# A recommendation tower: a reordered first period, and one table's rows gathered by SyncE for three tiles

**Profile.** One profiled execution on the slowest core, in us unless ns is written; L12 is line 12 of the kernel. 1 busy time (PEld: TensorE's weight loads), 2 busy tenths in 40 slices (PEclk: granted clock), 3 DMA queues, 4 the chain that ended last, 5 costly groups with the idle time before them and its releaser, 6 DMA issues.

```text
span 369.3 us, 14161 instructions
## 1 busy us (share of the span) xinstructions
PE 350.6 (95%) x6024; PEld 305.5 (83%) x6024; DVE 245.6 (67%) x1012; ACT 173.4 (47%) x333; POOL 259.2 (70%) x272
## 2 busy tenths in 40 slices
PE   7899989879899999999999999999999999999897
PEld 7677869768789988898888988899888988887686
DVE  5999985861849938597639938399467958350330
ACT  2799973354423543354523634245522635244533
POOL 5878877777777777777777777777777777777100
PEclk9999999989999999999999999999999999999999
DMA  6987722352255224452263422552152521522300
GB/s 227 377 272 190 232 79 55 65 189 53 55 186 149 60 52 109 132 152 59 55 179 89 122 58 55 181 153 57 52 170 74 165 58 52 159 51 53 108 5 2
DMA packets 25215, 42.37 MB, mean 115 GB/s; under 512 B 6072, under 2 KB 14912, under 8 KB 25152
## 3 DMA queue, kind: packets, MB, share of 16 engines
q1 hardware_dynamic: 16560, 24.14, 20.5%
q0 software_dynamic: 8448, 17.32, 18.1%
q10 hardware_dynamic: 144, 0.01, 0.0%
HBM read 41.43 MB, written 0.01 MB: 112 GB/s over the span
## 4 chain that ended last, share of the span: by engine, by line
PE 71%; POOL 16%; issue 6%; ACT 2%; DVE 2%; DMA 2%; DVEq 0%; POOLq 0%
PE lookup_ps L383 29%; POOL rows L357 16%; PE gram_ps L410 11%; PE tower_ps L442 9%; PE tower_ps L450 7%; PE rows_ps L394 5%; PE tower_ps L440 4%; PE tower_ps L457 2%; DVE one_hot L891 1%; DMA ids_all<-in_ids_wide 1%; PE tower_ps L426 1%; ACT features L651 1%; DVE part_lo L880 1%; DMA rows<-in_tbl,index 1%; PE lookup_ps L586 1%
## 5 line engine op out<-in xcount | busy, mean ns | idle before, releaser
L357 POOL DMA_INDIRECT rows<-in_tbl,index x264 | 258.4, 979 | 83.3 <-issue 78.3
L891 DVE TENSOR_SCALAR one_hot<-ids_all,row_number 128x256 fp32r<-128x256 int32 (+1 forms) x547 | 179.3, 398 | 23.1 <-PE lookup_ps L383 19.7
L383 PE MATMUL lookup_ps<-one_hot,part_hi 128*128 128x256 f32 (+1 forms) x562 | 156.2, 311 | 3.9 <-ACT features L644 1.7
L383 PE MATMUL lookup_ps<-one_hot,part_lo 128*128 128x256 f32 (+1 forms) x562 | 149.5, 299 | 0.0
L383 PEld LDWEIGHTS lookup_ps<-one_hot,part_hi 128*128 128x128 f32 x562 | 106.5, 190 | 13.4 <-ACT features L644 4.5
L902 DVE STREAM_TRANSPOSE work<-work 128x32 f32<-128x32 f32 x416 | 54.2, 193 | 89.7 <-ACT work L670 89.2
L383 PEld LDWEIGHTS lookup_ps<-one_hot,part_lo 128*128 128x128 f32 x562 | 106.8, 190 | 3.2
L644 ACT COPY features<-lookup_ps 128x256 f32<-128x256 f32 x56 | 36.7, 668 | 69.7 <-PE lookup_ps L383 69.6
L410 PEld LDWEIGHTS gram_ps<-features 128*26 128x26 f32 x4096 | 43.5, 103 | 21.9 <-issue 15.4
L410 PE MATMUL gram_ps<-features 128*26 128x26 f32 x4096 | 52.7, 191 | 4.7 <-issue 2.4
L394 PE MATMUL rows_ps<-ident,rows 128*128 128x128 f32 x264 | 37.2, 275 | 4.6 <-DMA rows<-in_tbl,index 2.8
(11 more groups left out here) (69 smaller groups left out, 169.1 us busy)
## 6 DMA issues: line engine op xcount, KB each, us to landing
ids_all<-in_ids_rows SPq DMA_DIRECT2D x56, 128.0 KB, 4.2
w1z<-in_w SPq DMA_DIRECT2D x8, 768.0 KB
rows<-in_tbl,index POOLq DMA_INDIRECT x264
ids_all<-in_ids_wide SPq DMA_DIRECT2D x10, 256.0 KB, 6.2
rows<-in_tbl SPq DMA_DIRECT2D x3, 512.0 KB, 8.2
work<-in_tbl SPq DMA_DIRECT2D x2, 640.0 KB, 6.2
dense_t<-in_dense_cols SPq DMA_DIRECT2D x8, 128.0 KB, 6.1
w1z<-in_tbl SPq DMA_DIRECT2D x1, 640.0 KB, 5.7
```

What stands on the lines that cost most here:

```text
L357: nc.gpsimd.indirect_dma_start(rows[:, k % RING, i, :], None, tables[(GATHERED + ONE_HOT[NO - 1:])[n]], bass.IndirectOffsetOnAxis(ap=index ...
L383: mm = nc.tensor.matmul(lookup_columns(k), part[:, c, :], one_hot_of(i), start=(c == 0 and part is part_hi[u]), stop=(c == slices[u] - 1 a ...
L891: nc.vector.tensor_scalar(one_hot_of(i), ids_of(k)[0:ROWS, :], row_number[0:ROWS, int(slices[u] != min(slices)), c:c + 1], None, ALU.is_eq ...
```

**Timings so far.**

| | before |
|---|---|
| median of 3 runs | 372.03 us (370.0 to 373.05) |
| profiled execution | 371.08 us, span 369.3 us |
| PE busy | 350.6 us (95%) |
| PEld busy | 305.5 us (83%) |
| POOL busy | 259.2 us (70%), 264 gathers of 979 ns |
| DVE busy | 245.6 us (67%) |
| ACT busy | 173.4 us (47%) |
| PE busy from 50 to 80 us | 24.54 of 30 us |
| PE busy from 80 to 95 us | 13.65 of 15 us, granted clock 0.91 |
| PE busy from 95 to 320 us | 221.8 of 225 us |

**Computes.**

```python
e = jnp.stack([tbl_0[ids[:, 0]], ..., tbl_25[ids[:, 25]]], axis=1)
combined = jnp.concatenate([dense[:, None, :], e], axis=1)            # 2048 x 27 x 128
interactions = jnp.einsum('bnd,bmd->bnm', combined, combined)
z = jnp.concatenate([dense, interactions[:, _TRIU_I, _TRIU_J]], axis=1)
h = jnp.concatenate([z, dense], axis=1)                               # 2048 x 607
h = jnp.maximum(h @ W_top1 + b_top1, 0.0)                             # 512
h = jnp.maximum(h @ W_top2 + b_top2, 0.0)                             # 256
y = h @ W_top3
```

**Modification.** In the first period the order of TensorE's and ScalarE's steps is new: the steps of tile 1's and tile 2's products, the tower of group 0, the lookups of group 2 and the turned rows of tiles 2 and 3 are placed anew, and the loop over groups begins at group 2. On VectorE, turn_products(1) and make_table(2, 4) change places. For tiles 5, 9 and 13, the last gathered table's rows are no longer fetched by GpSimd: SyncE loads the row numbers into registers, eight at a time, and issues one transfer for each row, between its loads of indices.

```diff
+BY_SYNC = (5, 9, 13)
+SYNC_TABLE = GATHERED[NG - 1]
+CHUNK = 8
+CHUNKS = TILE // CHUNK
+BY_POOL = [n - (q == TGROUPS - 1 and tile in BY_SYNC) for n, (tile, q) in zip(UNIT_TABLES, UNITS)]
...
         rows = sb("rows", [P, RING, 4, D])
+        sync_rows = sb("sync_rows", [P, D])
...
 def load_w1z(job):
-                    sp.wait_ge(gram_done, 4)
+                    sp.wait_ge(gram_done, 3)
...
+            def gather_rows(tile, chunk):
+                j, at = BY_SYNC.index(tile), chunk * CHUNK
+                if chunk == 0 and j:
+                    sp.wait_ge(rows_turned, UNITS.index((BY_SYNC[j - 1], TGROUPS - 1)) + 1)
+                _, found = nc.values_load_multi_w_load_instructions(ids_sync[j:j + 1, at:at + CHUNK], engines=(mybir.EngineType.SP,),
+                                                                    min_val=0, max_val=tables[SYNC_TABLE].shape[0] - 1)
+                for i, row in enumerate(found):
+                    sp.dma_start(sync_rows[at + i:at + i + 1, :], tables[SYNC_TABLE][bass.ds(row, 1), :]).then_inc(sync_rows_landed[j], 16)
...
             for u in range(EARLY):
                 load_ids(NO + u)
+                gather_rows(5, u)
             for group in range(1, GROUPS):
...
                         load_ids(table_at(group + 1, u))
+                        if group == 1:
+                            gather_rows(5, u)
+                        if group == 2 and u < CHUNKS - NO:
+                            gather_rows(5, NO + u)
+                        if group in (3, 5) and 4 <= u < NO - 1:
+                            gather_rows(2 * group + 3, u - 4)
+                        if group in (4, 6) and u < NO - 1:
+                            gather_rows(2 * group + 1, NO - 5 + u)
+                        if group in (4, 6) and u in (0, 1):
+                            gather_rows(2 * group + 1, CHUNKS - 2 + u)
...
 # GpSimd
-                for i in range(UNIT_TABLES[k]):
+                for i in range(BY_POOL[k]):
...
 # TensorE: lookup
-                if group == 2 and u < EARLY:
-                    pe.wait_ge(lookup_copied, NO)
+                if group == 2 and u < PENDING:
+                    pe.wait_ge(lookup_copied, min(NO - 1 + u, NO))
...
 # TensorE: turn_rows
+                if BY_POOL[k] < UNIT_TABLES[k]:
+                    pe.wait_ge(sync_rows_landed[BY_SYNC.index(tile)], TILE * 16)
+                    mm = nc.tensor.transpose(rows_ps[k % 2][:, 3 * P:4 * P], sync_rows[:], ident[:])
...
 # TensorE: order of the first period
+            lookup(2, 0)
             gram(0, 0, 0)
             turn_rows(1, 0)
             turn_rows(1, 1)
             gram(0, 0, 1)
-            lookup(2, 0)
+            lookup(2, 1)
             gram(0, 1, 0)
             turn_rows(1, 2)
             turn_rows(1, 3)
             gram(0, 1, 1)
-            lookup(2, 1)
+            lookup(2, 2)
             gram(1, 0, 0)
-            lookup(2, 2)
+            turn_rows(2, 0)
+            turn_rows(2, 1)
             gram(1, 0, 1)
+            lookup(2, 3)
             gram(1, 1, 0)
-            lookup(2, 3)
             gram(1, 1, 1)
-            (then the loop's steps for group 1, as for the later groups)
+            turn_rows(2, 2)
+            lookup(2, 4)
+            for n in range(ZSLICES):
+                pairs(n, 0)
+            turn_rows(2, 3)
+            layer1(0, 0)
+            gram(2, 0, 0)
+            layer1(1, 0)
+            gram(2, 0, 1)
+            layer1(2, 0)
+            gram(2, 1, 0)
+            layer1(3, 0)
+            gram(2, 1, 1)
+            lookup(2, 5)
+            turn_rows(3, 0)
+            turn_rows(3, 1)
+            layer2(0, 0)
+            lookup(2, 6)
+            layer2(1, 0)
+            lookup(2, 7)
+            layer3(0)
+            turn_rows(3, 2)
+            turn_rows(3, 3)
+            lookup(2, 8)
+            gram(3, 0, 0)
+            gram(3, 0, 1)
+            lookup(2, 9)
+            gram(3, 1, 0)
+            gram(3, 1, 1)
+            for group in range(2, LAST):
...
 # VectorE
             turn_products(0)
             make_table(2, 3)
+            turn_products(1)
             make_table(2, 4)
-            turn_products(1)
             make_table(2, 5)
```

More of the change, by code:

```diff
@@ L44 @@
 EARLY = 4
+PENDING = 4
 WARM = 14
@@ L89, in step_at, with build @@
     return job * NSTEPS + STEPS[kind] + n
-def build(nc, dense_cols, ids_wide, ids_rows, ids_cols, tables, w1, w2, vectors, y):
+def build(nc, dense_cols, ids_wide, ids_rows, ids_cols, ids_sync, tables, w1, w2, vectors, y):
     slices = [tables[f].shape[0] // ROWS for f in ONE_HOT]
@@ L162, in build @@
         rows_landed = [sem(f"rows_landed{i}") for i in range(RING)]
+        sync_rows_landed = [sem(f"sync_rows_landed{j}") for j in range(len(BY_SYNC))]
         w1d_landed = sem("w1d_landed")
@@ L232, in rows_due @@
         def rows_due(k):
-            return 16 * sum(UNIT_TABLES[k % RING:k + 1:RING])
+            return 16 * sum(BY_POOL[k % RING:k + 1:RING])
         by_scalar = [first_slice[u] + c for u in range(NO) for c in range(slices[u] - SCALAR_SLICES[u], slices[u])]
@@ L477, in _ @@
             gram(0, 1, 1)
-            lookup(2, 1)
+            lookup(2, 2)
             gram(1, 0, 0)
-            lookup(2, 2)
+            turn_rows(2, 0)
+            turn_rows(2, 1)
             gram(1, 0, 1)
+            lookup(2, 3)
             gram(1, 1, 0)
-            lookup(2, 3)
             gram(1, 1, 1)
-            for group in range(1, LAST):
+            turn_rows(2, 2)
[28 more added lines that the diff above has]
+            for group in range(2, LAST):
                 even, odd, job = 2 * group, 2 * group + 1, group - 1
                 def ahead(u):
-                    if u < tables_of(group + 1) and not (group == 1 and u < EARLY):
+                    if u < tables_of(group + 1):
                         lookup(group + 1, u)
@@ L495, in fifth @@
                         turn_rows(tile, TGROUPS)
[L497 to L518, removed]
+                ahead(0)
+                turn_rows(even, 0)
+                pairs(0, job)
+                ahead(1)
+                turn_rows(even, 1)
+                pairs(1, job)
+                ahead(2)
+                turn_rows(even, 2)
+                pairs(2, job)
+                ahead(3)
+                turn_rows(even, 3)
+                fifth(even)
+                ahead(4)
                 gram(even, 0, 0)
@@ L739, in _ @@
             copy_products(0, 1)
+            copy_rows(2, 0)
+            copy_rows(2, 1)
             copy_products(1, 0)
             copy_products(1, 1)
-            for u in range(EARLY):
+            for u in range(PENDING):
                 copy_lookup(2, u)
-            for group in range(1, LAST):
+            copy_rows(2, 2)
+            copy_lookup(2, 4)
+            copy_dense(2)
+            copy_dense(3)
+            for n in range(ZSLICES):
+                copy_pairs(n, 0)
+            copy_rows(2, 3)
+            relu1(0, 0)
+            relu1(1, 0)
+            copy_products(2, 0)
+            relu1(2, 0)
+            relu1(3, 0)
+            copy_products(2, 1)
+            copy_lookup(2, 5)
+            copy_rows(3, 0)
+            copy_rows(3, 1)
+            relu2(0, 0)
+            copy_lookup(2, 6)
+            relu2(1, 0)
+            copy_lookup(2, 7)
+            copy_y(0)
+            copy_rows(3, 2)
+            copy_rows(3, 3)
+            copy_lookup(2, 8)
+            copy_products(3, 0)
+            copy_lookup(2, 9)
+            copy_products(3, 1)
+            for group in range(2, LAST):
                 even, odd, job = 2 * group, 2 * group + 1, group - 1
                 def ahead(u):
-                    if u < tables_of(group + 1) and not (group == 1 and u < EARLY):
+                    if u < tables_of(group + 1):
                         copy_lookup(group + 1, u)
@@ L754, in fifth @@
                         copy_rows(tile, TGROUPS)
[L756 to L781, removed]
+                ahead(0)
+                copy_rows(even, 0)
+                copy_pairs(0, job)
+                ahead(1)
+                copy_rows(even, 1)
+                copy_pairs(1, job)
+                ahead(2)
+                copy_rows(even, 2)
+                copy_pairs(2, job)
+                copy_dense(even)
+                ahead(3)
+                copy_rows(even, 3)
+                fifth(even)
+                copy_dense(odd)
+                ahead(4)
                 relu1(0, job)
@@ L978 @@
         given("ids_cols", ids[:, GATHERED + ONE_HOT[NO - 1:]].reshape(TILES, TILE, NG + 1).transpose(1, 0, 2).reshape(TILE, TILES * (NG + 1))),
+        given("ids_sync", np.stack([ids[t * TILE:(t + 1) * TILE, SYNC_TABLE] for t in BY_SYNC])),
         [given(f"tbl_{f}", whole(inputs[f"tbl_{f}"]) if f in ONE_HOT else inputs[f"tbl_{f}"]) for f in range(TABLES)],
```

**After the run.** The kernel now needs 47.4% more time.

The changed kernel takes 547.59 us (median of 4 runs, 547.14 to 548.13) against 371.46 us for the kernel before, measured beside it (4 runs): 1.474 times as long, 95% interval 1.468 to 1.481.

The account below looks back on a forecast made before the run. The prediction took TensorE to bound the kernel from about 95 us, with changes coming between 50 and 115 us. Its sum was 372.0 - 5.9 + 3.6 + 4.2 + 1 = 374.9, say 375 us, range 367.5 to 380.

Parts of the forecast that it names:

- idle times of TensorE between 50 and 95 us: Four TensorE gaps of 1.45, 1.66, 1.45 and 1.33 us, together 5.9 us, removable; first and last expected to go.
- two new waits of 3.6 and 4.2 us: TensorE waits for one-hot rows made behind turn_products, before lookup(2, 4) (3.6 us) and lookup(3, 0) (4.2 us).
- about 1 us: Rows of tile 2, turned earlier in the new order, may cost about 1 us more.
- the one on SyncE: Eight transfers at about 0.47 us take 3.7 us, plus row-number loads; 16 chunks over some 90 us just fit.
- its own best case: Tower steps and lookups fill old idle times, queued work hides both waits: 367 us; faster by over 1% had 0.2.
- three gathers fewer on GpSimd: Some 3.7 us less work on GpSimd, which no row of the kernel before shows as a limit late on.

**Why the prediction was wrong.**

The main cause of the measured 547.6 us is SyncE. It works its list in order, and in that list stand both the index rows that every lookup needs and the row-by-row gather: 48 chunks of eight rows, 16 for each of the tiles 5, 9 and 13. A chunk takes about 8 us of SyncE: two loads from memory into registers, one after the other (1.06 and 0.90 us by their medians), eight register steps and tests, and eight transfers at 0.39 us. A period of two tiles took 42.4 to 42.7 us before; where its list holds 11 chunks it takes about 100 us. In it VectorE waits for index rows (185.5 us over the whole kernel, 0.2 before), TensorE for VectorE's one-hot rows (93.0 us) and, twice for some 21 us, for the gathered rows themselves. With the new order alone, and no gather by SyncE, the kernel took 378.15 us (the kernel before 373.37 beside it). With the row numbers not loaded, but all 384 transfers kept (of fixed rows), it took 381.47 us; with the numbers loaded and one transfer for eight rows, 427.37 us. So loading the numbers and the register steps alone overfill the fullest periods, and the eight transfers of a chunk come on top.

Where the time is lost is read from SyncE's loads of W1, the weights of the tower's first layer, one for each period of two tiles: it closes the period's index rows and waits until TensorE is done with that layer for the group before. With the new order alone these marks are

```profile
94.20 0.38 SPq L293 DMA_DIRECT2D w1z<-in_w  x1
...
152.13 0.38 SPq L293 DMA_DIRECT2D w1z<-in_w  x1
...
194.36 0.38 SPq L293 DMA_DIRECT2D w1z<-in_w  x1
...
236.80 0.38 SPq L293 DMA_DIRECT2D w1z<-in_w  x1
...
279.68 0.38 SPq L293 DMA_DIRECT2D w1z<-in_w  x1
...
322.11 0.38 SPq L293 DMA_DIRECT2D w1z<-in_w  x1
```

| stretch | new order alone, us | changed kernel, us | more | chunks |
|---|---|---|---|---|
| to the first mark | 94.2 | 121.3 | 27.1 | 10 |
| to the second | 57.9 | 61.6 | 3.7 | 6 |
| to the third | 42.2 | 55.2 | 13.0 | 5 |
| to the fourth | 42.4 | 99.0 | 56.5 | 11 |
| to the fifth | 42.9 | 54.8 | 11.9 | 5 |
| to the sixth | 42.4 | 100.8 | 58.4 | 11 |
| to the end | 54.6 | 53.1 | -1.5 | 0 |

The column adds up to 169.1 us, the difference of the two profiled spans (545.8 and 376.7), as it must; 114.9 us of it lie in the two periods with 11 chunks and 30.8 us ahead of the second mark, where tile 5's chunks stand. With the new order alone SyncE has time to spare at these loads, 183.9 us of waiting for TensorE; in the changed kernel it is 50.0 us, 26.1 of it behind the last chunk.

Step by step:

- On the new order the prediction said that idle times of TensorE between 50 and 95 us would go, that two new waits of 3.6 and 4.2 us would come behind VectorE's transposes, one before lookup(2, 4) and one at the border to the next group, and that the sum would be some 3 us slower. The two waits came, 2.95 and 4.39 us with the new order alone, and the kernel is 4.8 us slower. The sum took off all four idle times, 5.9 us, though the text expected only two of them, 2.8 us, to go. All four are gone from their places, but TensorE waits 1.68 and 0.80 us for gathered rows at two others, where the forecast had about 1 us. That the changed kernel is slower, as forecast, is no merit of this sum: the new order is 4.8 of the 176 us.
- Behind the second of these waits TensorE's clock is low for a while: in the run of the new order alone the granted clock is 0.80, 0.50 and 0.56 in three parts of 3 us from 117 to 126 us, where the kernel before has 1.00 from 110 to 145 us. The sixteen lookup matmuls there take 3.55 us, where twenty take 2.57 us before it, at 111.79 us; by that some 1.5 us are lost, an estimate. The forecast had no term for it.
- The step that failed is the one on SyncE: "16 of these chunks for a tile are spread over some 90 us, which I expect just to fit, with a risk that index rows come late". The time came out at 375 us because SyncE's work was put at nothing in the sum, and it was mis-sized twice. The transfers were priced from a row (about 0.47 us each, measured 0.39), but the loads of the row numbers had no row and were passed over with "plus the loads"; the measured chunk is about 8 us, of which loads and register steps are more than half. Sixteen of them are some 128 us, which do not fit into 90 us however they are spread. And they are not spread evenly: the diff puts 11 of the 16 for tiles 9 and 13 into one period of some 42.5 us. Even with one transfer in place of eight, 11 chunks made that period 66.5 and 68.2 us long.
- The range ended at 380 us (and its lower end, 367.5 us, left out the 367 us that the prediction named as its own best case), as though a late index row could cost a few microseconds. A list that is longer than its period has no such bound: the period goes on until the list is done, and in these two until TensorE has run the steps behind the last gathered rows, some 8 us more; the loss is paid again in the next period that is overfull.
- The prediction counted nothing for the three gathers fewer on GpSimd (some 3.7 us of it), and no gain shows. In the changed kernel GpSimd waits 128.5 us for TensorE to free places in the ring of gathered rows.

The Trainium skill, "Runtime: NRT & Kernel Launch", section "Instruction fetch mechanics", gives about 200 ns for each register that TENSOR_LOAD fills, also in bulk. By that, eight numbers would be an estimated 1.6 us. This trace differs: it has 0.90 us for eight, and a second load of 1.06 us for the address alone, so the count of load instructions weighs more here than the count of registers. The Trainium skill, "DMA: Bandwidth & Descriptors", section "Issuing engine by pattern", assigns indirect transfers to GpSimd. The traces agree with that choice here: GpSimd gathers 128 rows in one instruction of 0.98 us, and SyncE spends some 16 x 8 = 128 us on the same rows.

TensorE's own slowdown is a consequence and not a second cause, as far as these runs show: its busy time grew by 39.3 us (350.6 to 389.9) as it ran at a lower clock in the starved stretches (0.71 on average from 230 to 290 us), but there SyncE's list set the pace. Where TensorE goes on after tile 9's last gathered rows, from 330.4 to 334.1 us, the granted clock is 0.51, about the lower of its two levels (1.2 of 2.4 GHz), and sixteen lookup matmuls take 3.7 us where they take 2.2 us at 300 us with the clock at 1.00: some 1.5 us of that period, an estimate, against the 56.5 us that it is too long. What the kernel would take at full clock with the same list was not tried.

**What to carry to other kernels.**

When work is moved to an engine that looks idle, add up that engine's whole list for the fullest period, with every load, register step and issue, and compare it with the length of the period; if one term has no row, bound it and let the range show it. An engine that only issues transfers is not free when other engines' inputs stand behind the new work in its list. Row numbers that must go through registers cost more here than the transfers they address (4.7 to 4.9 us against 3.1 for eight rows), and for 128 rows one indirect instruction on GpSimd takes 0.98 us of issuing where SyncE takes some 128 us.

**What the runs showed of the hardware.**

- Loading eight numbers from memory into SyncE's registers took two loads of 1.06 and 0.90 us (medians of 48), followed for each number by a register step of 147 ns and a range test of 18 ns, with gaps: 4.7 to 4.9 us in all before the first transfer.
- A transfer of one row at a register's address took 0.39 us of SyncE (3.12 us for eight), one at a fixed address 0.29 us (4.70 us for sixteen).
- 384 extra transfers of 512 bytes did not make index rows land later: with the transfers kept and no row numbers loaded they landed in 3.4 us (median), with the new order alone in 3.9.
